# Attention output kept in rows: sums gathered by DMA into a compact table, reciprocals spread back, product and residual on GpSimd

## The chip, the core and the metric

The kernel runs on one core of a Trainium2 chip. The metric is the time of one execution on the device in microseconds (us). A core has TensorE (PE; its weight loads are listed as PEld), VectorE (DVE), ScalarE (ACT), GpSimd (POOL) and SyncE (SP), each with an instruction stream of its own that runs in order, and 16 DMA engines that all streams share. Streams wait for each other by semaphores.

## What is computed

For 32 batches of 128 x 512 the reference adds a cross-attention of 8 heads to `x`, and then a feed-forward layer with two experts, of which each row takes one:

```python
qh = _layernorm(x).reshape(b * h, d // h, m)          # heads split the 128 rows: 16 rows a head
qk = jnp.einsum('bdm,bdn->bmn', qh, kh) * scale       # 512 x 512 a head
ret = jnp.einsum('bmn,bcn->bcm', softmax(qk), vh)     # kh = vh = ctx_2048
x = x + ret.reshape(b, c, m)
...
top_idx = argmax(softmax(x_flat @ w_router.T))        # 4096 rows, one of 2 experts each
x = x + ffn(_layernorm(x))                            # 512 -> 2048 -> 512, leaky square between
```

## The kernel before

**Two phases.** In the first a software pipeline takes one batch per iteration, `it` = -3 to 32. In the second the 4096 rows, sorted by expert, go through the experts. The change touches the first phase alone.

**An iteration** has eight steps `s`, and a step has four places `j` and an end place (written (s, j) below). At each place TensorE issues a pair of matmuls: `shift` writes scores of the present batch into one of three `a_bank`s for ScalarE, which takes the exponential (`exps`, L739); `score` writes scores of a later batch into one of four `v_bank`s for VectorE, which takes the row maximum (`maximum`, L1185). Once in a step comes `product` (L940), exponentials times values, with columns of ones beside the values so that the sums of the exponentials come out too. Four products make half an output (four heads) in the single `o_bank`. A bank is filled again only when its reader is done, so TensorE can be three banks ahead of ScalarE and four ahead of VectorE, and since its stream is in order, a wait on one holds back the other.

**The extra work** stands at fixed places, set by hand in tables (`V_MORE`, `A_MORE`, `PRODUCT_AT`) and in the streams: transposes on TensorE, copies on ScalarE (`queries`, `key_parts`, `query_parts`, `take_weights`, `o_evac`, `next_values`), splitting into high and low parts on GpSimd. `o_evac(it, 0)` at the end of step 3 empties `o_bank`, and `product` of step 4 waits for it (`o_moved0`).

**The attention output before.** Each half is copied to `o_sb` (64 partitions of output and 64 of sums, in groups of 32), transposed on TensorE (L898, at (6, 0) and at (0, 1) of the next iteration), divided on VectorE (`norm`, L1174 and L1176), transposed back (L979, at (2, 4)), and added to the input on VectorE (`residual`, L1194). Then follow `row_stats` (3, 1), `row_moments` (3, 4), `difference` (4, 2) with the router's weights (L1209), `choose` (4, 3), the rank matmuls on TensorE at (6, 2), which wait for `choose` (`one_done`), `ranks` on ScalarE, `place` on GpSimd, and a scatter of the rows by an indirect DMA.

Of the kernel before, what the change touches and what calls it, by code (L numbers as in the profile page):

```python
# [5 lines left out]
ALU = mybir.AluOpType  # L6
# [16 lines left out]
def build_program(nc, x, ctx, w_router, w_fc, w_proj, out):  # L23
# [38 lines left out]

    up_t = nc.dram_tensor("up_t", (NE, HB, P, 2 * KC * P), F32, kind="Internal").ap()
# [14 lines left out]
    with ExitStack() as outer:  # L78
# [46 lines left out]
        o_norm = sb("o_norm", [P, NCH, D], F32)  # L125
        rsum = sb("rsum", [P, NCH, GH], F32)
# [90 lines left out]
        rsum_done = [sem("rsum_done0"), sem("rsum_done1")]  # L217
# [53 lines left out]
        V_MORE = {0: 1, 2: 4, 4: 3, 6: 0}  # L271
        A_MORE = {1: 1, 3: 4, 5: 1, 6: 2}
        PRODUCT_AT = (3, 4, 3, 3, 2, 1, 2, 2)
# [18 lines left out]
        def v_exists(it, s, j):  # L292
            return has(score_unit(it, s, j)[0]) if j < MORE else has(it + {0: -1, 2: -1, 4: 1, 6: 0}[s])

        def a_exists(it, s, j):
            return has(quad(it, s)[0]) if j < MORE else has(it + {1: 0, 3: 0, 5: 3, 6: -1}[s])
# [28 lines left out]
        def v_slot(it, s, j):  # L325

            if drained(it, s):
                n = DRAIN_V.index((it, s, j))
                return drain_v_bank[n % 2], v_through(*(DRAIN_V[n - 2] if n >= 2 else LAST_MAXIMUM))
            n = V_ORDER.index((s, j))  # L330
            return v_bank[n % len(v_bank)], filled(V_ORDER, v_exists, it, n - len(v_bank) + 1)
# [88 lines left out]
        def _(sp):  # L420
# [26 lines left out]
            def step(it, r):  # L447
# [151 lines left out]
        def _(pool):  # L599
# [26 lines left out]
            def values(it, b, g, slot):  # L626

                wait(pool, pv_done, NQ * (b - 1) + NCH * (g + 1))
                pool.wait_ge(a_read, a_through(it - 1, 5, MORE))
                pool.tensor_copy(  # L630
                    vt[:, g, :, :, 0:DH],
                    vt_next[:, slot, :].rearrange("p (c d h) -> p c h d", d=DH, h=GH)[:, :, 2 * g:2 * g + 2, :],
                ).then_inc(v_half[g], 1)
# [10 lines left out]

            def place(it, b, slot_r):


                pool.wait_ge(a_read, a_through(it, 6, MORE))
# [18 lines left out]
            def step(it, r):  # L667
# [16 lines left out]
                if has(it - 1):  # L684
                    power(row[:, last, M + 1:M + 2], row[:, last, M + 1:M + 2], ve2, mv2_done, ve2_done, rstd2_done, it - 1)
# [39 lines left out]
        def _(sc):  # L725
# [16 lines left out]
            def step(it, r):  # L742
# [7 lines left out]
                for s in range(NQ):  # L750
                    if s == 2 and has(b):
                        key_parts(it, b)
# [10 lines left out]
                    if s == 6 and has(it - 1):  # L763
# [5 lines left out]
                    if s == 7 and has(it):  # L769
                        o_evac(it, 1)  # L770
                    exps(it, s, range(2, GH))
                    if s == 3 and has(it):
                        o_evac(it, 0)
                        take_weights(it, s)
# [37 lines left out]
            def o_evac(b, g):  # L812
                sc.wait_ge(pv_done, NQ * b + NCH * (g + 1))

                if not isinstance(b, int) or b > 0:
                    sc.wait_ge(v_filled, v_through(b, 0, MORE) if g else v_through(b - 1, 6, MORE))
# [75 lines left out]
        def _(pe):  # L892
# [51 lines left out]
            def more_for_scalar(it, s):  # L944
# [14 lines left out]
                if s == 6:  # L959
# [6 lines left out]
            def more_for_vector(it, r, s):  # L966
# [5 lines left out]
                if s == 0:  # L972
                    pe.wait_ge(o_moved[1], it)
                    transposed(o_sb[:, 1, :], bank, v_filled)
                if s == 2:

                    pe.wait_ge(v_read, v_through(it, 0, MORE))
                    for k in range(NCH):
                        last = nc.tensor.transpose(bank[:, k * P:(k + 1) * P], o_norm[:, k, :], ident[:, :])  # L979
                    last.then_inc(v_filled, 1)  # L980
# [5 lines left out]
                if s == 6:  # L986
                    pe.wait_ge(o_moved[0], it + 1)
                    transposed(o_sb[:, 0, :], bank, v_filled)
# [145 lines left out]
        def _(dve):  # L1134
            nc.vector.memset(vt[:, :, :, :, DH:2 * DH], 1.0).then_inc(v_const, 1)
# [30 lines left out]
            def norm(it, s, b, g):  # L1166

                dve.wait_ge(v_filled, v_through(it, s, MORE))
                if s == 0:
                    dve.wait_ge(v_read, v_through(it - 1, 6, MORE))  # L1170
                elif b > 0:
                    dve.wait_ge(v_read, v_through(it, 0, MORE))
                got = v_slot(it, s, MORE)[0][:, :].rearrange("p (j h r) -> p j h r", j=NCH, h=GH)
                nc.vector.reciprocal(rsum[:, :, :], got[:, :, :, DH]).then_inc(rsum_done[g], 1)  # L1174
                dve.wait_ge(rsum_done[g], b + 1)
                nc.vector.tensor_tensor(  # L1176
                    o_norm[:, :, g * GH * DH:(g + 1) * GH * DH].rearrange("p j (h r) -> p j h r", h=GH),
                    got[:, :, :, 0:DH], rsum[:, :, :].unsqueeze(3).to_broadcast([P, NCH, GH, DH]),
                    ALU.mult).then_inc(v_read, 1)
# [8 lines left out]
            def residual(it, b, r):  # L1188

                dve.wait_ge(v_filled, v_through(it, 2, MORE))  # L1190
                dve.wait_ge(res_loaded, 16 * (b + 1))
                if not isinstance(b, int) or b >= RING:
                    dve.wait_ge(scattered, 16 * (b - RING + 1))
                nc.vector.tensor_tensor(row[:, r, 0:M], v_slot(it, 2, MORE)[0][:, :], x_res[:, :],  # L1194
                                        ALU.add).then_inc(v_read, 1)

            def row_stats(it, b, r):

                dve.wait_ge(v_read, v_through(it, 2, MORE))
# [20 lines left out]
            def step(it, r):  # L1220
                b, last, lr = it + 3, it - 1, (r + 2) % RING
                for s in range(NQ):
                    for j in range(NCH + 1):
                        if (s, j) == (0, 0) and b:
# [3 lines left out]
                        if (s, j) == (0, 1) and b:  # L1228
# [16 lines left out]
                        if (s, j) == (6, 0) and has(it):  # L1245
                            norm(it, s, it, 0)
# [185 lines left out]
```

## Time and profile before

| | |
|---|---|
| median of 3 runs | 1635.32 us (1633.42 to 1635.44) |
| the profiled execution | 1635.68 us; its span, first to last instruction, 1634.0 us |
| PE, DVE, ACT, POOL busy over the span | 96%, 63%, 57%, 28% |
| mean granted TensorE clock | 0.99 of full speed |
| DMA | 306.93 MB, mean 188 GB/s |

Shares over the whole span mix the two phases: the first ends about halfway. TensorE's busy time contains modelled ends of pipelined matmuls. What an iteration costs is read from timelines, from start to start.

### The profile page before, as it was taken

How to read it: one execution, taken by the hardware profiler on the slowest of the kernel's cores; microseconds unless marked ns; L12 is line 12 of the kernel's file. 1: busy time of each engine (PE TensorE's matmuls, PEld its weight loads, DVE VectorE, ACT ScalarE, POOL GpSimd, SP SyncE). 2: the span in 40 equal slices, each digit the busy share in tenths (PEclk: the TensorE clock that was granted, in tenths of full speed). 3: DMA queues.
4: the chain of work that ended last, by engine and by line, in shares of the span. 5: the costliest groups of instructions: out<-in, count | busy, mean ns of one | idle time of the engine just before them, and what ended most of it. 6: DMA issues, size and time to landing. Idle time of an engine off the chain costs nothing. (4 is left out here: it accounts for less than half of the span.)

```text
span 1634.0 us, 25146 instructions
## 1 busy us (share of the span) xinstructions
PE 1567.3 (96%) x8340; PEld 957.4 (59%) x8340; DVE 1035.0 (63%) x1887; ACT 932.4 (57%) x1752; POOL 451.0 (28%) x817
## 2 busy tenths in 40 slices
PE   5999999999999999999949999999999999999997
PEld 2444444444444444444327877888888888888885
DVE  7899999999999999999623233233333323333322
ACT  2788888888888888888823323333333333333332
POOL 4354554554554554554420000010100001010100
PEclk9999999999999999999979999999999999999999
DMA  4455545546656656645346657676666766666640
GB/s 149 146 169 172 184 164 177 184 160 207 208 172 209 209 169 211 209 167 182 96 162 235 265 195 262 207 214 208 210 211 187 224 193 212 210 211 184 211 142 26
DMA packets 156944, 306.93 MB, mean 188 GB/s; under 512 B 12241, under 2 KB 49105, under 8 KB 156049
## 3 DMA queue, kind: packets, MB, share of 16 engines
q1 hardware_dynamic: 151536, 288.21, 54.3%
q0 software_dynamic: 5280, 17.11, 2.6%
q8 instruction: 69, 1.13, 0.3%
q14 instruction: 59, 0.48, 0.1%
HBM read 202.18 MB, written 50.92 MB: 155 GB/s over the span
## 5 line engine op out<-in xcount | busy, mean ns | idle before, releaser
L1185 DVE TENSOR_REDUCE maxes<-v_bank 128x1 f32<-128x512 f32 x1024 | 633.7, 676 | 6.8 <-PE v_bank L911 5.3
L739 ACT ACTIVATE probs<-a_bank 128x512 f32<-128x512 f32 x1007 | 537.9, 606 | 117.0 <-PE a_bank L926 110.7
L911 PE MATMUL v_bank<-kst,qst 64*128 64x512 f32 x1024 | 417.8, 478 | 13.1 <-DMA qst<-pad_row 8.5
L926 PE MATMUL a_bank<-qst,kst 64*128 64x512 f32 x1007 | 375.8, 450 | 6.5 <-ACT probs L739 6.5
L926 PEld LDWEIGHTS a_bank<-qst,kst 64*128 64x128 f32 x1007 | 167.5, 186 | 286.3 <-ACT probs L739 192.2
L1335 DVE TENSOR_TENSOR leaky<-v_bank,half_h 128x512 f32<-128x512 f32 x132 | 91.2, 691 | 338.2 <-ACT half_h L845 338.1
L845 ACT ACTIVATE half_h<-v_bank 128x512 f32<-128x512 f32 x132 | 78.9, 598 | 383.1 <-PE v_bank L1072 334.1
L940 PE MATMUL o_bank<-probs,vt 128*32 128x512 f32 x2048 | 273.7, 606 | 5.7 <-ACT probs L739 5.0
L716 POOL DMA_INDIRECT out<-rows_in x33 | 34.7, 1051 | 751.2 <-DVE rows_in L1359 745.7
L1093 PE MATMUL a_bank<-w_buf,act_t 128*128 128x512 f32 x864 | 223.4, 397 | 0.0
L911 PEld LDWEIGHTS v_bank<-kst,qst 64*128 64x128 f32 x1024 | 178.7, 189 | 52.9 <-DVE maxes L1185 34.5
L1072 PE MATMUL v_bank<-f_even,w_buf 128*128 128x512 f32 x768 | 189.3, 396 | 0.0
L1093 PEld LDWEIGHTS a_bank<-w_buf,act_t 128*128 128x128 f32 x864 | 161.0, 188 | 38.0
L1346 DVE TENSOR_TENSOR act_t<-act,act_t 128x512 fp32r<-128x512 f32 x112 | 77.5, 692 | 144.4 <-ACT act_t L863 144.4
L1072 PEld LDWEIGHTS v_bank<-f_even,w_buf 128*128 128x128 f32 x768 | 144.3, 188 | 35.0
L1072 PE MATMUL v_bank<-f_single,w_buf 128*128 128x512 f32 x576 | 142.2, 396 | 0.0
L852 ACT ACTIVATE act<-leaky 128x512 f32<-128x512 f32 x132 | 83.4, 632 | 100.3 <-DVE leaky L1335 100.3
L1072 PEld LDWEIGHTS v_bank<-f_single,w_buf 128*128 128x128 f32 x576 | 108.3, 188 | 26.2
L642 POOL TENSOR_TENSOR w_parts<-w_raw,w_parts 128x512 fp32r<-128x512 f32 x64 | 82.0, 1282 | 5.3
L940 PEld LDWEIGHTS o_bank<-probs,vt 128*32 128x32 f32 x2048 | 41.3, 108 | 69.5 <-ACT probs L739 36.9
L863 ACT ACTIVATE act_t<-act 128x512 fp32r<-128x512 f32 x112 | 70.9, 633 | 3.5
L1093 PE MATMUL v_bank<-w_buf,act_t 128*128 128x512 f32 x240 | 69.4, 397 | 0.0
(133 smaller groups left out, 1525.0 us busy)
## 6 DMA issues: line engine op xcount, KB each, us to landing
w_buf<-up_t SPq DMA_DIRECT2D x120, 512.0 KB, 4.2
w_buf<-down_t SPq DMA_DIRECT2D x120, 512.0 KB, 4.2
kst<-kparts SPq DMA_DIRECT2D x96, 256.0 KB, 4.8
qst<-qparts SPq DMA_DIRECT2D x96, 256.0 KB
up_t<-w_parts SPq DMA_DIRECT2D x32, 512.0 KB, 3.9
down_t<-w_parts SPq DMA_DIRECT2D x32, 512.0 KB, 4.7
w_buf<-up_t SPq DMA_DIRECT2D x6, 2048.0 KB, 11.5
w_buf<-down_t SPq DMA_DIRECT2D x6, 2048.0 KB, 10.4
```

The costliest lines, as they stand in the source:

```text
L642: pool.tensor_tensor(w_parts[w][:, LO, :, :], w_raw[w][:, :, :], w_parts[w][:, HI, :, :].bitcast(F32), ALU.subtract).then_inc(w_split[w], 1)
L739: nc.scalar.activation(probs[:, q % 4, j, :], a_slot(it, s, j)[0][:, :], ACT.Exp, scale=SCALE).then_inc(a_read, 1)
L845: nc.scalar.activation(half_h[:, u % 2, :], t_slot(entry)[0][:, :], ACT.Copy, scale=0.5).then_inc(half_done, 1)
L852: nc.scalar.activation(act[:, u % 2, :], leaky[:, u % 2, :], ACT.Square).then_inc(act_done, 1)
L911: nc.tensor.matmul(bank[:, :], qst[top:top + HALF, slot, hp, c * P:(c + 1) * P], kst[top:top + HALF, slot, hp, :], start=True, stop=True). ...
L926: nc.tensor.matmul(bank[:, :], kst[top:top + HALF, slot, hp, c * P:(c + 1) * P], qst[top:top + HALF, slot, hp, :], start=True, stop=True). ...
L940: last = nc.tensor.matmul(o_bank[32 * hh:32 * hh + 32, :], vt[:, g, 2 * c + hh % 2, hh // 2, :], probs[:, q % 4, hh, :], start=(c == 0), s ...
L1072: last = nc.tensor.matmul(bank[:, :], weights[:, n % STREAM, w, k, :], features(q)[:, a, k, :], start=(k == 0 and (w, a) == (HI, HI)), sto ...
L1093: last = nc.tensor.matmul(y_bank[tile % len(y_bank)][:, :], act_t[:, u % ACTS, a, t * P:(t + 1) * P], weights[:, n % STREAM, w, :], start= ...
L1185: nc.vector.reduce_max(maxes[:, score_slot(r, s), n:n + 1], v_slot(it, s, j)[0][:, :], AX.X).then_inc(v_read, 1)
L1335: nc.vector.tensor_tensor(leaky[:, u % 2, :], t_slot(entry)[0][:, :], half_h[:, u % 2, :], ALU.max).then_inc(t_read, 1)
L1346: nc.vector.tensor_tensor(act_t[:, u % ACTS, LO, :], act[:, u % 2, :], act_t[:, u % ACTS, HI, :].bitcast(F32), ALU.subtract).then_inc(a_lo ...
```

## The change

The values and the columns of ones are interleaved, so that in `o_sb` every even partition is output and every odd one holds a sum. No transposes and no `norm` are left. ScalarE's own stream issues six DMAs an iteration: `send` (after each half) takes four rows of sums to the compact table `o_den` (128 x 32) and the 64 output rows to `row`; `store_reciprocals` takes the table, after one VectorE `reciprocal`, to memory; `spread_reciprocals` brings it back as `o_scale` (128 x 512), each head's row on 16 partitions. GpSimd multiplies and adds the residual (`scale_rows`), and VectorE's statistics wait for that. `difference` and `choose` move from step 4 to steps 6 and 7, the rank matmuls from (6, 2) to (7, 2), and GpSimd waits for the difference before its next copy.

```diff
-        V_MORE = {0: 1, 2: 4, 4: 3, 6: 0}
-        A_MORE = {1: 1, 3: 4, 5: 1, 6: 2}
-        PRODUCT_AT = (3, 4, 3, 3, 2, 1, 2, 2)
+        V_MORE = {4: 3}
+        A_MORE = {1: 1, 3: 4, 5: 1, 7: 2}
+        PRODUCT_AT = (4, 4, 4, 3, 3, 4, 3, 2)
...
-                    if it > 0:
-                        sp.wait_ge(v_read, v_through(it, 2, MORE))
+                    wait(sp, summed, it)
                     sp.dma_start(x_res[:, :], x[it]).then_inc(res_loaded, 16)
...
+            def scale_rows(b, slot_r):
+
+                pool.wait_ge(scale_loaded, 16 * (b + 1))
+                pool.wait_ge(o_sent[0], 32 * (b + 1))
+                pool.wait_ge(o_sent[1], 32 * (b + 1))
+                pool.tensor_tensor(row[:, slot_r, 0:M], row[:, slot_r, 0:M], o_scale[:, :], ALU.mult).then_inc(scaled, 1)
+                pool.wait_ge(scaled, b + 1)
+                pool.wait_ge(res_loaded, 16 * (b + 1))
+                pool.tensor_tensor(row[:, slot_r, 0:M], row[:, slot_r, 0:M], x_res[:, :], ALU.add).then_inc(summed, 1)
...
+                if has(it - 1):
+                    scale_rows(it - 1, last)
+                if has(it):
+                    split_weights(it, 1)
+                if has(it - 1):
+                    power(row[:, last, M + 1:M + 2], row[:, last, M + 1:M + 2], ve2, mv2_done, ve2_done, rstd2_done, it - 1)
+                    pool.wait_ge(ldiff_done, it)
                 if has(it + 1):
                     values(it, it + 1, 0, (r + 1) % RING)
-                if has(it):
-                    split_weights(it, 1)
...
                     exps(it, s, range(1))
+                    if s == 0 and has(it - 1):
+                        send(it - 1, 1)
                     if s == 1 and has(it):
                         take_weights(it, s)
                     if s == 2 and has(b):
-                        queries(it, b)
+                        key_parts(it, b)
+                    if s == 2 and has(it - 1):
+                        store_reciprocals(it - 1)
+                    if s == 3 and has(it - 1):
+                        spread_reciprocals(it - 1)
+                    if s == 4 and has(it):
+                        send(it, 0)
...
+            def send(b, g):
+
+                half = slice(g * HALF, (g + 1) * HALF)
+                sc.wait_ge(o_moved[g], b + 1)
+                wait(sc, rec_stored, 16 * b)
...
+                nc.scalar.dma_start(o_den[half, :], o_sb[1:P:32, g, :]).then_inc(o_sent[g], 16)
+                nc.scalar.dma_start(row[half, b % RING, 0:M], o_sb[0:P:2, g, :]).then_inc(o_sent[g], 16)
...
-                        if (s, j) == (0, 1) and has(last):
-                            norm(it, s, last, 1)
...
-                            if (s, j) == (2, 4):
-                                residual(it, last, lr)
-                            if (s, j) == (3, 1):
+                            if (s, j) == (1, 3):
+                                reciprocals(last)
+                            if (s, j) == (5, 3):
                                 row_stats(it, last, lr)
-                            if (s, j) == (3, 4):
+                            if (s, j) == (6, 1):
                                 row_moments(last, lr)
-                            if (s, j) == (4, 2):
+                            if (s, j) == (6, 2):
                                 difference(last, lr)
-                            if (s, j) == (4, 3):
+                            if (s, j) == (7, 0):
                                 choose(last, lr)
...
-                        if (s, j) == (6, 0) and has(it):
-                            norm(it, s, it, 0)
```

ScalarE's stream from step 2 to step 4, before (`kparts`, `qf` and `qparts` are the parts of the next keys and queries, `w_raw` weights, `o_sb` the first output half):

```order
L795 ACTIVATE kparts<-c_in 128x512 [waits k_stacked,c_loaded]
L739 ACTIVATE probs<-a_bank 128x512 [waits pv_done,a_filled]
L788 ACTIVATE qf<-x_in,bias,rstd 128x512 [waits q_lo_done,x_loaded,bias1_done]
L739 ACTIVATE probs<-a_bank 128x512 [waits a_filled] x3
L800 ACTIVATE qparts<-qf 128x512 [waits q_stacked,q_done]
L739 ACTIVATE probs<-a_bank 128x512 [waits pv_done,a_filled]
L739 ACTIVATE probs<-a_bank 128x512 [waits a_filled] x3
L817 ACTIVATE o_sb<-o_bank 128x512 [waits v_filled,pv_done]
L808 ACTIVATE w_raw<-a_bank 128x512 [waits w_split1,a_filled]
L739 ACTIVATE probs<-a_bank 128x512 [waits pv_done,a_filled]
L739 ACTIVATE probs<-a_bank 128x512 [waits a_filled] x3
```

And of the change, from the store of the reciprocals in step 2:

```order
L812 DMA rec_rows<-o_den 128x32 [waits scale_loaded,rec_done]
L753 ACTIVATE probs<-a_bank 128x512 [waits a_filled] x3
L845 ACTIVATE qparts<-qf 128x512 [waits q_stacked,q_done]
L753 ACTIVATE probs<-a_bank 128x512 [waits pv_done,a_filled]
L819 DMA o_scale<-rec_rows 128x1x512 [waits scaled,rec_stored]
L753 ACTIVATE probs<-a_bank 128x512 [waits a_filled] x3
L853 ACTIVATE w_raw<-a_bank 128x512 [waits w_split1,a_filled]
L861 ACTIVATE o_sb<-o_bank 128x512 [waits o_sent0,pv_done]
L753 ACTIVATE probs<-a_bank 128x512 [waits pv_done,a_filled]
L805 DMA o_den<-o_sb 64x1x32 [waits scattered,rec_stored,o_moved0]
L806 DMA row<-o_sb 64x512
L753 ACTIVATE probs<-a_bank 128x512 [waits a_filled] x3
```

The copy of the output half now stands behind the copy of the weights, and four DMAs stand between the exponentials; the two of the other `send` stand in step 0.

TensorE's stream in step 6 before, around the rank matmuls (`to_one` is VectorE's choice for each row):

```order
L926 MATMUL a_bank<-qst,kst 128x512 [waits a_read]
L911 MATMUL v_bank<-kst,qst 128x512 [waits v_read]
L962 MATMUL a_bank<-to_one,upper 128x1 [waits a_read,one_done]
L963 MATMUL a_bank<-to_one,ones 128x1
L940 MATMUL o_bank<-probs,vt 32x512 [waits a_read]
L940 MATMUL o_bank<-probs,vt 32x512 x3
```

The same piece of the change, now in step 7:

```order
L970 MATMUL a_bank<-qst,kst 128x512 [waits a_read]
L955 MATMUL v_bank<-kst,qst 128x512 [waits v_read]
L1006 MATMUL a_bank<-to_one,upper 128x1 [waits a_read,one_done]
L1007 MATMUL a_bank<-to_one,ones 128x1
L984 MATMUL o_bank<-probs,vt 32x512 [waits a_read]
L984 MATMUL o_bank<-probs,vt 32x512 x3
```

The neighbours are the same, but on VectorE `choose` stood at (4, 3), seven places ahead of this wait, and stands now at (7, 0), two places ahead of it.

## Rows read from the trace of the kernel before

**Rows 1.** Busy time in one stretch: length, PE, PEld, DVE, ACT, POOL, clock, DMA, GB/s

```profile
300.00:400.00 100.00, 98.70 (x634) 41.77 (x634) 99.39 (x188) 84.97 (x168) 52.59 (x98) 1.00 0.54 182
```

**Rows 2.** Timeline of VectorE: start, us, engine, line, operation, shapes, count

```profile
402.78 0.68 DVE L1194 TENSOR_TENSOR row<-v_bank,x_res 128x512 f32<-128x512 f32 x1
...
420.81 6.63 DVE L1185 TENSOR_REDUCE maxes<-v_bank 128x1 f32<-128x512 f32 x11
427.35 0.68 DVE L1194 TENSOR_TENSOR row<-v_bank,x_res 128x512 f32<-128x512 f32 x1
427.95 0.68 DVE L1185 TENSOR_REDUCE maxes<-v_bank 128x1 f32<-128x512 f32 x1
...
432.19 1.68 DVE L1209 SCALAR_TENSOR_TENSOR weighted<-row,wdiff 128x512 f32<-128x512 f32 x1
...
437.96 0.23 DVE L1174 RECIPROCAL rsum<-v_bank 128x16 f32<-128x16 f32 x1
...
438.57 5.00 DVE L1185 TENSOR_REDUCE maxes<-v_bank 128x1 f32<-128x512 f32 x8
```

**Rows 3.** Groups in 200 to 700 us: count, busy us, mean ns, idle before

```profile
L739 ACT ACTIVATE probs<-a_bank 128x512 f32<-128x512 f32 x653 | 348.4, 606 | 70.6 <-PE a_bank L926 66.4
...
L1209 DVE SCALAR_TENSOR_TENSOR weighted<-row,wdiff 128x512 f32<-128x512 f32 x20 | 33.4, 1668 | 0.0
```

**Rows 4.** Timeline of ScalarE, same iteration; in brackets the idle time before

```profile
425.15 0.80 ACT L788 ACTIVATE qf<-x_in,bias,rstd 128x512 f32<-128x512 f32 x1
425.86 1.56 ACT L739 ACTIVATE probs<-a_bank 128x512 f32<-128x512 f32 x3
427.29 0.65 ACT L800 ACTIVATE qparts<-qf 128x512 fp32r<-128x512 f32 x1
427.81 2.25 ACT L739 ACTIVATE probs<-a_bank 128x512 f32<-128x512 f32 x4
429.95 0.59 ACT L817 ACTIVATE o_sb<-o_bank 128x512 f32<-128x512 f32 x1
430.43 0.60 ACT L808 ACTIVATE w_raw<-a_bank 128x512 f32<-128x512 f32 x1
...
439.58 2.06 ACT L739 ACTIVATE probs<-a_bank 128x512 f32<-128x512 f32 x4 [1.01 <-PE a_bank L926]
```

**Rows 5.** Timeline of TensorE, same iteration

```profile
430.69 1.07 PE L940 MATMUL o_bank<-probs,vt 128*32 128x512 f32 x8
...
437.91 0.18 PE L962 MATMUL a_bank<-to_one,upper 128*128 128x1 bf16 x1
...
438.04 1.06 PE L940 MATMUL o_bank<-probs,vt 128*32 128x512 f32 x8
439.04 0.50 PE L926 MATMUL a_bank<-qst,kst 64*128 64x512 f32 x1
```

**Rows 6.** Timeline of GpSimd around VectorE's difference at 432.19

```profile
432.04 1.28 POOL L688 TENSOR_TENSOR qparts<-qf,qparts 128x512 fp32r<-128x512 f32 x1
433.26 1.20 POOL L630 COPY vt<-vt_next 128x256 f32<-128x256 f32 x1
```

**Rows 7.** Timeline of VectorE: a difference with GpSimd idle beside it

```profile
798.79 0.75 DVE L1209 SCALAR_TENSOR_TENSOR weighted<-row,wdiff 128x512 f32<-128x512 f32 x1
```

**Rows 8.** Timeline of SyncE: what issuing one DMA takes of its stream

```profile
436.68 0.58 SPq L491 DMA_DIRECT2D x_res<-in_x  x1
...
769.23 0.43 SPq L528 DMA_DIRECT2D wst<-in_L_ffn_w_fc  x1
```

**Rows 9.** DMA issues in 400 to 450 us: size, median us to landing

```profile
x_in<-in_x SPq DMA_DIRECT2D x2, 256.0 KB, 3.2
...
wst<-in_L_ffn_w_proj SPq DMA_DIRECT2D x2, 256.0 KB, 6.6
```

**Rows 10.** The end of the first phase: last output copy, last row statistics

```profile
829.67 0.60 ACT L817 ACTIVATE o_sb<-o_bank 128x512 f32<-128x512 f32 x1 [1.19 <-PE o_bank L940]
...
833.33 0.69 DVE L1200 BATCH_NORM_STATS2 stats<-row 128x6 f32<-128x512 f32 x1
```

More of the change, by code:

```diff
@@ L124, in build_program @@
         o_sb = sb("o_sb", [P, NG, M], F32)
-        o_norm = sb("o_norm", [P, NCH, D], F32)
-        rsum = sb("rsum", [P, NCH, GH], F32)
+        o_scale = sb("o_scale", [P, M], F32)
+        o_den = sb("o_den", [P, H * NCH], F32)
         row = sb("row", [P, RING, ROW], F32)
@@ L292, in v_exists @@
         def v_exists(it, s, j):
-            return has(score_unit(it, s, j)[0]) if j < MORE else has(it + {0: -1, 2: -1, 4: 1, 6: 0}[s])
+            return has(score_unit(it, s, j)[0]) if j < MORE else has(it + {4: 1}[s])
         def a_exists(it, s, j):
-            return has(quad(it, s)[0]) if j < MORE else has(it + {1: 0, 3: 0, 5: 3, 6: -1}[s])
+            return has(quad(it, s)[0]) if j < MORE else has(it + {1: 0, 3: 0, 5: 3, 7: -1}[s])
         def filled(order, exists, it, place):
@@ L330, in v_slot @@
             n = V_ORDER.index((s, j))
-            return v_bank[n % len(v_bank)], filled(V_ORDER, v_exists, it, n - len(v_bank) + 1)
+            return v_bank[(it * len(V_ORDER) + n) % len(v_bank)], filled(V_ORDER, v_exists, it, n - len(v_bank) + 1)
         def a_slot(it, s, j):
@@ L683, in step @@
                                        ALU.subtract).then_inc(k_lo_done, 1)
-                if has(it - 1):
-                    power(row[:, last, M + 1:M + 2], row[:, last, M + 1:M + 2], ve2, mv2_done, ve2_done, rstd2_done, it - 1)
                 if has(b):
@@ L751, in step @@
                     if s == 2 and has(b):
-                        key_parts(it, b)
+                        queries(it, b)
                     if s == 3 and has(b):
@@ L762, in step @@
                     exps(it, s, range(1, 2))
-                    if s == 6 and has(it - 1):
+                    if s == 7 and has(it):
+                        o_evac(it, 1)
+                    if s == 7 and has(it - 1):
                         sc.wait_ge(a_filled, a_through(it, s, MORE))
@@ L768, in step, with store_reciprocals, spread_reciprocals @@
                                              ACT.Copy).then_inc(a_read, 1)
-                    if s == 7 and has(it):
-                        o_evac(it, 1)
                     exps(it, s, range(2, GH))
                     if s == 3 and has(it):
+                        take_weights(it, s)
                         o_evac(it, 0)
-                        take_weights(it, s)
+            def send(b, g):
+                half = slice(g * HALF, (g + 1) * HALF)
+                sc.wait_ge(o_moved[g], b + 1)
+                wait(sc, rec_stored, 16 * b)
+                if b >= RING:
+                    sc.wait_ge(scattered, 16 * (b - RING + 1))
+                nc.scalar.dma_start(o_den[half, :], o_sb[1:P:32, g, :]).then_inc(o_sent[g], 16)
+                nc.scalar.dma_start(row[half, b % RING, 0:M], o_sb[0:P:2, g, :]).then_inc(o_sent[g], 16)
+            def store_reciprocals(b):
+                sc.wait_ge(rec_done, b + 1)
+                wait(sc, scale_loaded, 16 * b)
+                nc.scalar.dma_start(rec_rows.rearrange("h (k n) -> (h k) n", n=H * NCH),
+                                    o_den[:, :]).then_inc(rec_stored, 16)
+            def spread_reciprocals(b):
+                sc.wait_ge(rec_stored, 16 * (b + 1))
+                wait(sc, scaled, b)
+                nc.scalar.dma_start(o_scale[:, :], rec_rows.unsqueeze(1).to_broadcast([H, DH, M])).then_inc(scale_loaded, 16)
             def next_values(it, r, b):
@@ L813, in o_evac @@
                 sc.wait_ge(pv_done, NQ * b + NCH * (g + 1))
-                if not isinstance(b, int) or b > 0:
-                    sc.wait_ge(v_filled, v_through(b, 0, MORE) if g else v_through(b - 1, 6, MORE))
+                wait(sc, o_sent[g], 32 * b)
                 nc.scalar.activation(o_sb[:, g, :], o_bank[:, :], ACT.Copy).then_inc(o_moved[g], 1)
@@ L971, in more_for_vector @@
                 wait(pe, v_read, before)
[L972 to L980, printed above, removed]
                 if s == 4:
@@ L1164, in router, with reciprocals @@
                 dve.wait_ge(wdiff_ready, 1)
[L1166 to L1179, printed above, removed]
+            def reciprocals(b):
+                dve.wait_ge(o_sent[0], 32 * (b + 1))
+                dve.wait_ge(o_sent[1], 32 * (b + 1))
+                nc.vector.reciprocal(o_den[:, :], o_den[:, :]).then_inc(rec_done, 1)
             def maximum(it, r, s, j):
@@ L1186, in maximum @@
                                      AX.X).then_inc(v_read, 1)
[L1188 to L1195, printed above, removed]
             def row_stats(it, b, r):
-                dve.wait_ge(v_read, v_through(it, 2, MORE))
+                dve.wait_ge(summed, b + 1)
                 nc.vector.bn_stats(stats2[:, :], row[:, r, 0:M]).then_inc(stats2_done, 1)
@@ L1223, in step @@
                     for j in range(NCH + 1):
-                        if (s, j) == (0, 0) and b:
+                        if (s, j) == (0, 1) and b:
                             input_stats(b)
-                        if (s, j) == (0, 1) and has(last):
-                            norm(it, s, last, 1)
-                        if (s, j) == (0, 1) and b:
+                        if (s, j) == (0, 3) and b:
                             input_moments(b)
```

15 lines of the change are left out of this document (7 added, 8 removed).

## The prediction

> **What bounds the kernel now.** I read the busy times by stretch first. In the first phase VectorE is busy for 99.39 of 100 us, ScalarE for 85, GpSimd for 53 [rows 1]. TensorE shows 98.70, but its ends are modelled, so it is judged by who waits for it: in the groups ScalarE idles 66 us in 500 for TensorE [rows 3], and the timeline of ScalarE shows why: gaps of up to 1.01 us ahead of a run of exponentials [rows 4], which come when TensorE stands at a bank that VectorE has not read. So VectorE bounds the phase, and the others fit themselves to it. Next the timeline of VectorE gives an iteration: from one `residual` to the next, 427.35 - 402.78 = 24.57 us [rows 2]. The groups show 20 iterations in 500 us, which agrees (L1209, x20 [rows 3]). From the first steady iteration to the drain of the pipeline there are about 30 such iterations; what the change does to one counts 30 times.
>
> **The change on VectorE.** Durations here are from start to start, since ends overlap.
> - `maximum` stays: 11 in 427.35 - 420.81 = 6.54 us, 0.60 each [rows 2].
> - `norm` goes, twice: 438.57 - 437.96 = 0.61 each [rows 2], -1.22.
> - `residual` goes: 427.95 - 427.35 = 0.60 [rows 2].
> - The difference stays, but not its price. It takes 1.68 us where GpSimd works beside it on tiles in SBUF [rows 2, 6], 1668 ns on the mean [rows 3], and 0.75 us where GpSimd is idle [rows 7]. The change makes GpSimd wait for the difference and puts it behind GpSimd's large operations. If these are done by then, it costs 0.8 instead of 1.6: -0.8. If they are not, 0.
> - A reciprocal of 128x32 comes. Its nearest row is 0.23 for 128x16 [rows 2]; nothing to 0.4 for twice the size, I take 0.2.
>
> VectorE's own work falls from 24.57 to 24.57 - 1.22 - 0.60 - 0.8 + 0.2 = 22.15 us. TensorE loses twelve transposes an iteration, which bounded nothing.
>
> **What is given back.** With 2.4 us less on VectorE the others come close. Three terms:
>
> (a) *The rank matmuls.* They wait for `choose`, which VectorE now does only at (7, 0), with the banks of (7, 0) and (7, 1) behind it: 2 x 0.60 = 1.2 us of work. In TensorE's stream `product` and the pair of (7, 2) are queued behind this wait. From the rank matmul to the product 438.04 - 437.91 = 0.13, the product 439.04 - 438.04 = 1.00 [rows 5], from a pair to the start of its reader 439.58 - 439.04 = 0.54 [rows 4, 5], and the choice itself about 0.15: 1.8 us against 1.2. VectorE stands for 0.6 us an iteration. Before, seven places lay between, and this was hidden.
>
> (b) *ScalarE in steps 1 to 3.* An exponential takes 0.49 us (four in 2.06, less the overlapping end), a copy 430.43 - 429.95 = 0.48, `qparts` 0.52 (`kparts` the same), `qf` 425.86 - 425.15 = 0.71 [rows 4]. Steps 1, 2 and 3 hold 2.4, 3.2 and 3.4 us: 9.1, while VectorE has 12 maxima and the reciprocal there, 7.4. It gains 1.7 us on ScalarE. Four filled banks are 2.4 us of work, but half of that is the way round (read, pair, filled: 0.65 + 0.54), so 1.2 is absorbed, and 0.5 to 0.7 shows as a stand. Before, `residual` and the statistics (1.3 us) stood in these steps and covered it. I take 0.65.
>
> (c) *Six DMAs in ScalarE's stream.* No row shows a DMA issued there. SyncE's stream is taken for 0.58 us by one under load and for 0.43 near the phase's end [rows 8]. Bounds: nothing, if ScalarE works off instructions it already holds; 6 x 0.6 = 3.6 us, if it stands. I take that an instruction in flight (0.49) goes on beside the issue. A lone issue is then nearly covered, and so is the `send` of step 0, where ScalarE has slack. The `send` of step 4 has only one exponential between the copy it must wait for and itself: two issues of 0.43 to 0.6 less 0.49 leave 0.4 to 0.7, with `product` of step 4 late at the same place, since the copy it needs stands one copy (0.48) later than before, when it started 0.15 us after that copy's end (430.69 against 429.95 + 0.59) [rows 4, 5]. I take 0.5.
>
> An iteration: 22.15 + 0.6 + 0.65 + 0.5 = 23.9 us, 0.67 less; times 30, -20 us.
>
> By the Trainium skill (Advanced Engine Details and Errata, "Sequencer Loop" and "Engine Queue Depths") ScalarE's sequencer queues engine instructions, 8 deep, and others can be read and queued while a control instruction executes. No run here shows it. If a DMA issue counts as such a control instruction, (c) would be near zero.
>
> **The end of the phase.** The last output has no exponentials to hide behind. Before, 833.33 - 829.67 = 3.7 us lie between the last copy's start and the last `row_stats` [rows 10]. Now come the copy 0.6, two issues (1.0) and a landing, reciprocal 0.2, a store and a load with a landing each, two GpSimd operations of 1.28 [rows 6]. A landing takes 3.2 us with 256 KB under load [rows 9], issue included; unloaded and smaller I estimate 2.3 to 3: 0.6 + 0.5 + 7.5 + 0.2 + 2.7 = 11.5 us, 8 later than before (6 to 10). TensorE stands already; the second phase starts that much later.
>
> **The sum.** Profiled execution 1635.68 - 20 + 8 = 1624 us. That execution lies 0.4 us above the median, so the same number holds for it.
>
> **What must hold: the chain of the rows.** `row_stats` on VectorE waits for GpSimd's sum, with 11 maxima and the difference queued behind it in steps 5 to 7. The spread is issued in step 3, 13 us after the iteration's first maximum at the latest; landing 3.2 to 6.6 us [rows 9] (it shares the DMA engines with weights and inputs), GpSimd 2.7: its sum is there 5.9 to 9.3 us after the issue. VectorE reaches (5, 3) ten places and the shifts later, 7.5 to 8 us. Typical landings fit; the slowest come 1.5 us late. SyncE's load of `x_res` now waits for the sum as well, with the second weight store behind it; the stacks of keys and queries that follow are needed half an iteration later, so I price that at nothing, and at their 0.6 us issues if the cover goes.
>
> **The rivals.**
> - *Issues stand in full* (slower). ScalarE's work is 32 x 0.49 + 5 x 0.48 + 2 x 0.52 + 0.71 + 0.1 = 19.9 us; with 3.6 it is 23.5, and the standing falls in its full steps 2 to 4, not only in the slack ones: I reckon 0.3 to 0.4 more in each of steps 0, 2 and 3 than in my sum, so 24.9 an iteration, 30 x 0.33 + 8 = +18: 1654. The 8 us at the end set the point from which the change loses: 24.57 - 8 / 30 = 24.3 us an iteration, 0.4 above my forecast. For it: SyncE's rows. Against it: ScalarE has 3.5 us of idle time an iteration in the groups (70.6 in 20 iterations [rows 3]).
> - *Issues cost nothing*, the queue as above: 23.3 to 23.4 an iteration, -37 + 8: 1607; with (b) absorbed too, 22.75, 1589.
> - *The chain is late.* The `row_stats` wait costs 1 us an iteration on top: 24.9 or so, 1653. Landings near 6 us speak for it, typical ones of 3.2 against it.
> - *The difference stays contended*, since GpSimd's second weight split (1.28 us) is pushed behind the sum and runs into it: +0.8 an iteration, 1648. It needs a late chain as well, so it goes with that case.
>
> **Chances.** Forecast with its terms roughly as sized 0.42 (its own range 1608 to 1640, one in eight of it within 0.2% of before), cheap issues 0.20, issues in full 0.22, late chain with or without contention 0.16 (a fifth of it still near before). About 0.2%, or 3.3 us, is what a measurement of this kernel can tell from no change. Faster 0.57, same 0.11, slower 0.32. The range runs from 1594, where cheap issues and an absorbed (b) meet, to 1656, where a full price or a late chain ends.
>
> **What the profile of the change would show.** VectorE's start-to-start iteration near 23.9 and its busy share near 93%; L1223 at 0.75 us in the mean (1.6 would mean contention); idle ahead of the maximum of (7, 2), 0.6 us, put down to TensorE; ScalarE gaps around the `send` of step 4 of half a microsecond, and none around the others; no idle ahead of `row_stats`; the last `row_stats` 11 us behind the last copy. I am wrong if ScalarE stands at every issue, or if the wait for the sum shows in each iteration.

## The result, and the profile after

The changed kernel takes 1654.12 us (median of 4 runs, 1649.81 to 1662.14) against 1634.37 (1632.59 to 1635.44, 4 runs beside it): ratio 1.0128 [1.0086, 1.0170]. It is slower; 1624.0 and "faster" were forecast. The profiled execution took 1656.13 us. Line numbers moved: exponentials L753, maxima L1208, difference L1223, reciprocal L1202, row statistics L1214, `send` L805 and L806, store L812, spread L819.

Busy shares by stretch of the kernel after (columns as in [rows 1]):

```profile
100.00:200.00 100.00, 92.70 (x595) 34.43 (x593) 93.06 (x175) 85.69 (x171) 61.91 (x110) 1.00 0.60 198
...
400.00:500.00 100.00, 88.77 (x558) 33.10 (x550) 86.56 (x165) 80.83 (x160) 57.81 (x104) 1.00 0.63 204
```

VectorE starts at the forecast 93% and drops to 86.6%: the phase has two halves. The granted clock is 1.00 over 100 to 500 us, and 0.97 and 0.98 in the two hundreds behind that. The mean iteration, from the start of one difference to the next, is 24.28 us over the first 11 and 26.01 over the next 16, against 24.59 before in both. The later stretch is the one in which SyncE also loads a 512 KB block of the second phase's weights per iteration (L500). Timelines of VectorE, first one iteration of the early half, then the place of the reciprocal in the late half (brackets: idle time before, and its releaser):

```profile
230.01 1.89 DVE L1208 TENSOR_REDUCE maxes<-v_bank 128x1 f32<-128x512 f32 x3 [0.32 <-PE v_bank L955]
...
234.16 1.29 DVE L1208 TENSOR_REDUCE maxes<-v_bank 128x1 f32<-128x512 f32 x2 [0.45 <-PE v_bank L955]
235.36 0.68 DVE L1214 BATCH_NORM_STATS2 stats<-row 128x6 f32<-128x512 f32 x1
...
237.81 0.74 DVE L1223 SCALAR_TENSOR_TENSOR weighted<-row,wdiff 128x512 f32<-128x512 f32 x1
...
241.58 1.89 DVE L1208 TENSOR_REDUCE maxes<-v_bank 128x1 f32<-128x512 f32 x3 [0.56 <-PE v_bank L955]
...
247.73 0.35 DVE L1202 RECIPROCAL o_den<-o_den 128x32 f32<-128x32 f32 x1
```

```profile
418.49 2.45 DVE L1208 TENSOR_REDUCE maxes<-v_bank 128x1 f32<-128x512 f32 x4
423.14 0.35 DVE L1202 RECIPROCAL o_den<-o_den 128x32 f32<-128x32 f32 x1 [2.20 <-DMA row<-o_sb]
```

The difference takes 0.74 us instead of the 1.68 of [rows 2]; nothing is idle ahead of the statistics. I put the three gaps of the early half down to the work of steps 2 and 3 on ScalarE (0.32), the `send` of step 4 (0.45) and the rank matmuls (0.56). But at 423.14 VectorE stood 2.20 us for a DMA. ScalarE's timeline shows both ends of it:

```profile
415.71 0.56 ACTq L805 DMA_DIRECT2D o_den<-o_sb  x1
415.88 0.63 ACT L753 ACTIVATE probs<-a_bank 128x512 f32<-128x512 f32 x1
416.30 0.79 ACTq L806 DMA_DIRECT2D row<-o_sb  x1
...
423.89 1.58 ACT L753 ACTIVATE probs<-a_bank 128x512 f32<-128x512 f32 x3 [1.02 <-DVE o_den L1202]
...
427.24 0.62 ACTq L819 DMA_DIRECT2D o_scale<-rec_rows  x1
427.91 1.57 ACT L753 ACTIVATE probs<-a_bank 128x512 f32<-128x512 f32 x3 [1.27 <-PE a_bank L970]
```

`send` gives its two DMAs one semaphore, and the reciprocal, which reads only the sums, waits for both: for the 128 KB of rows issued at 416.30 too, there 6.8 us later (423.14). SyncE has issued a 512 KB load and six stacks of 256 KB ahead of and beside them:

```profile
410.29 0.96 SPq L500 DMA_DIRECT2D w_buf<-up_t  x1
411.48 2.34 SPq L462 DMA_DIRECT2D kst<-kparts  x3
413.91 2.63 SPq L467 DMA_DIRECT2D qst<-qparts  x3
```

ScalarE, whose store waits for the reciprocal, then stands as well. Waits of the kernel after in 200 to 700 us (total, times, longest):

```profile
DVE maxes L1208 <- PE v_bank L955: 34.4, 66, 1.7
DVE o_den L1202 <- DMA row<-o_sb: 21.8, 15, 2.6
ACT probs L753 <- issue: 14.7, 23, 0.7
```

The end of the phase, ScalarE and then VectorE, to compare with [rows 10]:

```profile
844.10 0.60 ACT L861 ACTIVATE o_sb<-o_bank 128x512 f32<-128x512 f32 x1 [1.19 <-PE o_bank L984]
```

```profile
848.02 0.35 DVE L1202 RECIPROCAL o_den<-o_den 128x32 f32<-128x32 f32 x1 [6.42 <-DMA row<-o_sb]
857.19 0.69 DVE L1214 BATCH_NORM_STATS2 stats<-row 128x6 f32<-128x512 f32 x1 [8.82 <-POOL row L654]
```

The last copy comes 14.4 us later than before (844.10 against 829.67), and 13.1 us instead of 3.7 follow it: 23.9 us in all. The iterations make 11 x -0.31 + 16 x 1.42 = 19.3 of it; the filling and emptying of the pipeline around them give 4.9 of that back ahead of the last copy. What follows `row_stats` got 3.4 us shorter (1656.13 - 857.19 against 1635.68 - 833.33).

### The profile page after: what moved, and what is told of

It reads as the page before. It is cut to its first block and busy times, and to the rows that moved or that the text cites. A ratio compares the mean times of both kernels' runs of the same rounds, so it can differ in the third digit from the quotient of the medians.

```text
span 1654.4 us, 24535 instructions
## 1 busy us (share of the span) xinstructions
PE 1519.9 (92%) x7956; PEld 898.9 (54%) x7956; DVE 974.2 (59%) x1759; ACT 928.3 (56%) x1752; POOL 517.2 (31%) x881
## 5 line engine op out<-in xcount | busy, mean ns | idle before, releaser
L1208 DVE TENSOR_REDUCE maxes<-v_bank 128x1 f32<-128x512 f32 x1024 | 642.4, 679 | 57.2 <-PE v_bank L955 53.3
L753 ACT ACTIVATE probs<-a_bank 128x512 f32<-128x512 f32 x1008 | 540.8, 615 | 104.6 <-PE a_bank L970 61.8
L955 PE MATMUL v_bank<-kst,qst 64*128 64x512 f32 x1024 | 422.6, 482 | 23.1 <-DVE maxes L1208 14.1
L970 PE MATMUL a_bank<-qst,kst 64*128 64x512 f32 x1008 | 408.1, 467 | 16.6 <-ACT probs L753 9.2
L970 PEld LDWEIGHTS a_bank<-qst,kst 64*128 64x128 f32 x1008 | 174.4, 186 | 357.6 <-ACT probs L753 262.7
L651 POOL TENSOR_TENSOR row<-row,o_scale 128x512 f32<-128x512 f32 x32 | 40.8, 1276 | 115.3 <-DMA o_scale<-rec_rows 115.3
```

The lines of the kernel that those rows point to most:

```text
L753: nc.scalar.activation(probs[:, q % 4, j, :], a_slot(it, s, j)[0][:, :], ACT.Exp, scale=SCALE).then_inc(a_read, 1)
L955: nc.tensor.matmul(bank[:, :], qst[top:top + HALF, slot, hp, c * P:(c + 1) * P], kst[top:top + HALF, slot, hp, :], start=True, stop=True). ...
L970: nc.tensor.matmul(bank[:, :], kst[top:top + HALF, slot, hp, c * P:(c + 1) * P], qst[top:top + HALF, slot, hp, :], start=True, stop=True). ...
L1208: nc.vector.reduce_max(maxes[:, score_slot(r, s), n:n + 1], v_slot(it, s, j)[0][:, :], AX.X).then_inc(v_read, 1)
```

## Experiments

The theory: the reciprocal's wait for the rows, priced nowhere in the prediction, took what the change gained. The rivals were the other terms: DMA issues, the rank matmuls, the contended difference. Below, "iterations" are the means over the first 11 and the next 16.

**Own semaphores.** The changed kernel, with a semaphore for each DMA of `send`:

```diff
...
-                dve.wait_ge(o_sent[0], 32 * (b + 1))
-                dve.wait_ge(o_sent[1], 32 * (b + 1))
+                dve.wait_ge(den_sent[0], 16 * (b + 1))
+                dve.wait_ge(den_sent[1], 16 * (b + 1))
```

> The change, with a semaphore of their own for the two copies of sums, so that VectorE's reciprocal waits for the 8 KB of sums and no longer for the 64 output rows issued behind them. Late landing theory: the 16 iterations in which a weight block is loaded ahead lose 1.4 us each before the reciprocal, because the rows land only 6 to 7 us after their issue behind the stacks and the block; the sums are issued 0.6 us earlier and are small, so most of that wait goes: 10 to 20 us less than the change, 1634 to 1644. Rival, the DMA issues on ScalarE are what costs: their number is the same, so the time stays within 3 us of the change.

Measured: 1632.54 us (10 runs), ratio to before 0.9996 [0.9983, 1.0009]; iterations 24.20 and 24.54. The waits in 200 to 700 us:

```profile
DVE maxes L1210 <- PE v_bank L957: 30.1, 74, 0.9
DVE o_den L1204 <- DMA o_den<-o_sb: 6.7, 8, 1.1
```

21.6 us are back by which wait the reciprocal has, with every DMA and issue kept. That settles the cause of the slower time. A part of it came by way of TensorE's clock: here it is granted 1.00 over 100 to 800 us, while in the kernel after it was 0.50 at 532.8 to 536.2, for instance, after a wait of 1.70 us at the reciprocal (525.07) and with TensorE's matmuls held up for 1.46 us (531.30). Own semaphores don't yet bring the forecast gain.

**No preload.** The changed kernel; the 16 loads of L500 issued behind the last iteration instead.

> The change, with the 16 loads of weight blocks into w_buf taken out of iterations 12 to 27 and issued after the last iteration, so that the total pays for them there (up to 16 x 512 KB, some 20 us more) and only the iteration counts. Late landing theory: iterations 12 to 27 take 24.2 us as iterations 0 to 11 do (26.0 in the change), with no wait before the reciprocal. Rival, what slows the second half is something else (ScalarE's issues, the clock): they stay near 26.

Measured: iterations 24.18 and 24.36, the last difference at 831.36 us instead of 858.13, and waits of the reciprocal of 2.4 us in 400 to 700 where they were 17.6. The time, 1650.13 us (one run), hardly moved, since the second phase now waits for its weights: 818.8 us follow the last difference, 798.0 in the kernel after. So the late landing needs that load beside it.

**Product first.** In the changed kernel the product of step 7 is issued one place earlier, ahead of the rank matmuls and of their wait for `choose`, and no longer between them and the pair of (7, 2).

```diff
-        PRODUCT_AT = (4, 4, 4, 3, 3, 4, 3, 2)
+        PRODUCT_AT = (4, 4, 4, 3, 3, 4, 3, 1)
```

> The change, with the product of step 7 one place earlier, ahead of the rank matmuls instead of behind them. Rank wait theory: behind the wait for VectorE's choice stand then only the rank matmuls and the pair, 0.14 + 0.13 + 0.54 = 0.8 us against 1.2 us of work, so the 0.56 us of idle time before the maximum of (7, 2) goes; 0.5 us x 28 iterations = 14 us less than the change at most, 7 or so if the late reciprocals hide half of it. Rival, VectorE's idle time there only moves to the next place where ScalarE is late: within 3 us of the change.

Measured: 1655.11 us, ratio 1.0120 [1.0103, 1.0137]; iterations 24.08 and 26.0. The idle time at (7, 2), 0.56 us, is gone, but 0.20 us an iteration is all that is won of it: the rest turns up elsewhere. In the time the rival holds.

**The hold alone.** The kernel before, in which only GpSimd waits for the difference, ahead of its query parts:

```diff
+                    pool.wait_ge(ldiff_done, it)
```

> The kernel before, with one line of the change: GpSimd waits for VectorE's weighted difference before it goes on to the query's low part. Contention theory: the difference falls from 1.66 to 0.75 us in every iteration, VectorE bounds the phase, so 0.9 x 28 = 25 us less than before, 1609. Rival, what GpSimd then does 1 us later (query parts, values, weights) is waited for, or another engine bounds at once: between 1625 and 1635.

Measured: 1610.12 us (1608.30 to 1610.22), ratio 0.9852 [0.9836, 0.9869]: the best of all versions. Its group, to compare with [rows 3]:

```profile
L1210 DVE SCALAR_TENSOR_TENSOR weighted<-row,wdiff 128x512 f32<-128x512 f32 x21 | 15.6, 742 | 0.0
```

1668 - 742 = 0.93 us, and the iteration fell by 0.93, to 23.66. VectorE stays 99.4% busy: in a stream without gaps, what one operation loses the iteration loses too. GpSimd stands 19.1 us in 20 iterations for it, and VectorE waits for none of it.

**Send later.** Own semaphores, and the `send` of step 4 put behind that step's fourth exponential.

> The change with the semaphore of its own, and the send of step 4 moved behind that step's last three exponentials. Issue theory: where the stream holds exponentials between the copy it must wait for and the DMAs, the two issues run beside them; the 0.68 us of idle time of ScalarE in step 4 goes, and VectorE's 0.45 us behind it: 0.3 to 0.5 us x 28 = 8 to 14 us less than with the semaphore alone (1632.5), 1619 to 1625. Rival, ScalarE is idle there because TensorE is late, whatever the place of the DMAs: within 3 us of 1632.5, or more, since the first half of the output leaves 2 us later.

Measured: 1641.83 us, ratio 1.0056 [1.0040, 1.0073]; iterations 24.47 and 24.83. Slower: the hole moved with the pair, and VectorE now stands 0.54 us one place later (236.35), where it had stood 0.45.

**The three together** (own semaphores, send later, product first).

> As the last, with the product of step 7 ahead of the rank matmuls too. If the stands of steps 4 and 7 are separate, their gains add (0.2 us an iteration came from the product alone): 23.6 us an iteration, 1614 to 1620. If VectorE's idle time moves to another place each time, it stays at the time of the last kernel, within 3 us.

Measured: 1644.04 us, ratio 1.0065 [1.0048, 1.0082]; iterations 24.36 and 24.87. It follows the run ahead of it.

**Not apart.** Own semaphores; GpSimd does the second weight split after the statistics' small operations, without waiting for the difference.

> The change with the semaphore of its own, and GpSimd no longer kept out of the weighted difference: the second weight split (0.61 + 1.28 us) stands behind the power and does not wait for VectorE. Contention theory: the difference takes 1.3 to 1.7 us instead of 0.74, and the iteration 0.6 to 0.9 us more than 24.2: 1649 to 1660. Rival, VectorE has idle time of 1.8 us an iteration by now, so that a slower difference is absorbed: within 3 us of 1632.5.

Measured: 1751.39 us, ratio 1.0729 [1.0706, 1.0753]; iterations 25.41 and 30.96. For contention it says nothing, since the difference still takes 0.745 us. The late split made SyncE's weight store late, which waits for it (L527: 78.6 us in 17 iterations, against 6.2 in 20 in the kernel after), and with it the stacks of keys and queries behind it, for which ScalarE then stands:

```profile
SPq L527 <- POOL w_parts L644: 78.6, 17, 4.8
```

```profile
309.99 0.63 ACT L845 ACTIVATE qparts<-qf 128x512 fp32r<-128x512 f32 x1 [1.51 <-DMA qst<-pad_row]
```

```profile
387.73 0.63 ACT L840 ACTIVATE kparts<-c_in 128x512 fp32r<-128x512 f32 x1 [4.18 <-DMA kst<-kparts]
```

This is the chain that I had priced at nothing. For the change as it is the price was right, as ScalarE never waits for the stacks there in the steady iterations; it has no room for the 5 us or so by which this edit puts the split further behind the sum. TensorE's granted clock (the column ahead of the last two) falls as well, and the wait comes first: it is still 1.00 while ScalarE stands its 4.18 us, and 0.50 from 387.7 on.

```profile
380.00:387.50 7.50, 4.82 (x33) 1.55 (x31) 5.42 (x10) 3.55 (x7) 3.22 (x6) 1.00 1.03 359
387.70:397.70 10.00, 8.31 (x35) 3.16 (x35) 4.65 (x8) 6.83 (x14) 3.88 (x4) 0.50 0.34 119
600.00:700.00 100.00, 81.78 (x445) 29.64 (x445) 69.81 (x130) 66.58 (x129) 47.27 (x80) 0.82 0.56 179
```

**No hold.** Own semaphores, without GpSimd's wait for the difference.

> Built on the kernel in which the reciprocal waits for its own 8 KB only (1632.5 us; iterations of 24.20 and 24.54 us). One line goes: GpSimd's wait for VectorE's difference in front of its copy of the value parts. My theory (the 0.74 us of the difference comes from GpSimd being idle there, which this wait brings about): the copy now runs beside the difference wherever GpSimd reaches it early, so the difference takes more than 0.74 us on the mean, up to the 1.67 of the kernel before. Half of it is what I expect, 1.0 to 1.3 us, and iterations 0.2 to 0.5 us longer: 1639 to 1648 us. The rival (GpSimd is late in its chain anyway, and the order of its work alone keeps it away from the difference): the difference stays at 0.74 to 0.8 us, and the time at 1631 to 1634 us.

Measured: 1632.78 us, ratio 0.9993 [0.9983, 1.0003]; the difference stays at 743 ns. My expectation failed, the rival holds: GpSimd is done with its 128x512 operations (at 234.69) before the moments reach it, so in the steady iterations it is the place in the stream that keeps the two apart. Only its copy of 128x256 now meets the last 0.3 us of the difference; the difference does not get longer by it, and the copy takes 0.81 us instead of 0.63:

```profile
236.60 0.74 DVE L1224 SCALAR_TENSOR_TENSOR weighted<-row,wdiff 128x512 f32<-128x512 f32 x1
```

```profile
237.03 0.81 POOL L632 COPY vt<-vt_next 128x256 f32<-128x256 f32 x1
```

In the drain of the kernel after, where the difference does meet a 128x512 operation, the price is there. VectorE, then GpSimd:

```profile
839.92 1.48 DVE L1223 SCALAR_TENSOR_TENSOR weighted<-row,wdiff 128x512 f32<-128x512 f32 x1
```

```profile
839.58 1.27 POOL L643 TENSOR_TENSOR w_parts<-w_raw,w_parts 128x512 fp32r<-128x512 f32 x1
```

**Two spare issues, in step 2 and in step 6.** Own semaphores, and each iteration two DMAs of 16 KB that nothing reads:

```diff
...
+                        for n in range(2):
+                            wait(sc, spared[n], 16 * it)
+                            nc.scalar.dma_start(spare[n], ident[:, 0:32]).then_inc(spared[n], 16)
...
```

> Built on the kernel in which the reciprocal waits for its own 8 KB only (1632.5 us; iterations of 24.20 and 24.54 us). Two more DMAs of 16 KB each (the identity's first 32 columns, stored to spare memory that nothing reads) are issued back to back on ScalarE in step 2 of every iteration, ahead of the spread of step 3; step 2 is one of its full steps. They cost no engine anything but their issues. My theory (a second issue behind another is not covered, and in a full step its time is VectorE's): 0.4 to 0.7 us an iteration, 12 to 21 us in all: 1644 to 1654 us. A rival (ScalarE holds instructions queued ahead, issues in a row cost nothing): 1631 to 1635 us. A second rival (issues stand in full at 0.32 to 0.56 us each): 0.9 to 1.1 us an iteration, 1660 us and more.

> The same two spare DMAs as in the run ahead of it, but issued in step 6, in which ScalarE has nothing but exponentials. My theory (the price of an issue is set by the slack of the step in which it stands): ScalarE catches up within the step or the next, no maximum waits for it, and the time stays within 4 us of 1632.5. The rival (an issue costs VectorE the same wherever it stands): the same time as in the run ahead, 1644 us or more.

Measured: in step 2 1651.64 us, ratio 1.0114 [1.0097, 1.0131], iterations 24.80 and 25.04; in step 6 1634.99 us, ratio 0.9998 [0.9986, 1.0010], iterations 24.31 and 24.70. The same two issues cost 19.1 us in a step where ScalarE is full, and 2.5, within the spread of the runs, in a slack one. In step 2, on ScalarE, and the stand that follows on VectorE a little later:

```profile
227.70 0.66 ACT L847 ACTIVATE kparts<-c_in 128x512 fp32r<-128x512 f32 x1
227.71 1.05 ACTq L784 DMA_DIRECT2D spare<-ident  x2
228.81 1.58 ACT L756 ACTIVATE probs<-a_bank 128x512 f32<-128x512 f32 x3 [0.45 <-PE a_bank L980]
```

```profile
232.43 0.69 DVE L1218 TENSOR_REDUCE maxes<-v_bank 128x1 f32<-128x512 f32 x1 [0.52 <-PE v_bank L965]
```

**Pairs split.** Own semaphores, and in steps 0 and 4 one exponential stands between the sums' issue and the rows':

```diff
...
+                    if s == 0 and has(it - 1):
+                        send_rows(it - 1, 1)
+                    if s == 4 and has(it):
+                        send_rows(it, 0)
...
```

> Built on the kernel in which the reciprocal waits for its own 8 KB only (1632.5 us; iterations of 24.20 and 24.54 us). In steps 0 and 4 the two issues of a send no longer stand behind one another: the sums go where they went, the rows one exponential later. My theory (the exponential that runs while an issue waits its turn covers one issue, and the second of a pair is the one that nothing covers): ScalarE's idle time of 0.68 us behind the pair falls to 0.1 to 0.2 us in each of the two steps, the iteration by 0.2 to 0.5 us, and the time to 1617 to 1628 us. The rival (an issue starts only when the instruction ahead of it has started, and the next one waits for the issue's end, so each issue leaves a hole of its own): the holes add up to the same 0.6 to 0.7 us, and the time stays at 1630 to 1636 us.

Measured: 1618.55 us (1613.58 to 1623.19), ratio 0.9914 [0.9891, 0.9938]; iterations 23.80 and 23.99. The pair in step 4, first in the kernel after, then here:

```profile
230.52 0.60 ACT L753 ACTIVATE probs<-a_bank 128x512 f32<-128x512 f32 x1
230.66 0.55 ACTq L805 DMA_DIRECT2D o_den<-o_sb  x1
231.25 0.51 ACTq L806 DMA_DIRECT2D row<-o_sb  x1
231.80 2.06 ACT L753 ACTIVATE probs<-a_bank 128x512 f32<-128x512 f32 x4 [0.68 <-issue]
```

```profile
225.86 0.60 ACT L754 ACTIVATE probs<-a_bank 128x512 f32<-128x512 f32 x1
226.00 0.55 ACTq L808 DMA_DIRECT2D o_den<-o_sb  x1
226.60 0.60 ACT L754 ACTIVATE probs<-a_bank 128x512 f32<-128x512 f32 x1
226.63 0.51 ACTq L815 DMA_DIRECT2D row<-o_sb  x1
227.19 1.61 ACT L754 ACTIVATE probs<-a_bank 128x512 f32<-128x512 f32 x3
```

The issues here start 0.03 to 0.14 us after the exponential ahead of them has started; others start even before it, as the one of the sums in step 0 of the kernel after (242.49, its exponential 242.65). The exponential behind an issue starts 0.04 to 0.05 us after the issue's end. An issue takes about as long as an exponential, so one fits under one exponential, and the second of a pair has nothing above it. VectorE's gap of 0.45 us behind step 4 (234.16 in the kernel after) is gone, which is the whole gain of the early half. In step 0 the rows' issue takes 1.09 us here (237.98), ScalarE still stands 0.46 us behind it, and VectorE has no gap in either version.

**Split and product first.**

> The kernel with own semaphores and split pairs (1618.6 us; iterations of 23.80 and 23.99 us), with one number changed besides: in step 7 the product of the weights is issued one place earlier, ahead of the pair of (7, 2), so that this pair no longer stands behind the wait for the choice and the product. My theory (the 0.56 us ahead of the maximum of (7, 2) is a stand of its own that nothing else absorbs, now that the send no longer stands in step 4): the iteration falls by 0.2 to 0.4 us, and the time to 1607 to 1614 us. The rival (the same work stands in the same place, and the idle time only moves to the next bank): 1616 to 1620 us, as it nearly was in the version with the late reciprocal.

Measured: 1617.39 us (1615.09 to 1619.21), ratio 0.9892 [0.9876, 0.9909]; iterations 23.52 and 24.13. The first 11 fell by 0.28, as the theory has it. The later 16 gained nothing; the reciprocal's wait in 400 to 700 us is 7.2 us here and 5.2 without the edit, and one iteration (from 375.0 us) took 27.5 us, without which the mean of the others is 23.9. The shorter iteration leaves the landing less time: this reading fits, and no run tests it. In the time the rival holds.

## Why the prediction was wrong

**The step that failed** is the sum of what is given back, which had (a), (b) and (c), and no term for the new reciprocal's own wait. My part on the chain of the rows looked for a late landing only where the chain ends, at `row_stats` (rightly at nothing there), and passed over the first place where it enters VectorE's stream. There all later maxima are queued behind, and ScalarE's store and spread too. It was worth 21.6 us: 1654.1 with it, 1632.5 without. My landings of 3.2 to 6.6 us [rows 9] would have shown it: from the rows' issue at 416.30 VectorE has 4.6 us of work to the reciprocal's place at 420.9. The late-chain rival's 1653 came near the time by another mechanism; issues in full, at 1654, would have lengthened all iterations alike.

**Also mis-sized.** With the wait mended an iteration takes 24.20 and 24.54, not 23.9. In the early half of that run (ten iterations), counted from start to start as in the forecast, VectorE stands 0.64 us ahead of the maximum of (7, 2), which is (a), forecast 0.6; 0.24, 0.18 and 0.41 ahead of those of (3, 0), (3, 3) and (4, 0), which I take for (b), 0.83 against 0.65; and 0.54 ahead of that of (5, 1), which is (c), forecast 0.5. (A gap in brackets reads about 0.09 less, as ends overlap.) So (b) is the term that was too small; no run isolates it. (c) was sized right: splitting the pairs takes its 0.54 down to 0.10 and brings 23.80 and 23.99. The `send` of step 0 is covered by slack, as I held: ScalarE stands there too (0.71 us at 244.00), against my sign of no other gap on it, but no maximum waits. The end cost 9.4 us instead of 8, and the excess was the shared semaphore's too. With its own, the last copy and the last row statistics stand 11.1 us apart, where I had 11.5:

```profile
820.91 0.60 ACT L863 ACTIVATE o_sb<-o_bank 128x512 f32<-128x512 f32 x1 [1.19 <-PE o_bank L986]
```

```profile
832.00 0.69 DVE L1216 BATCH_NORM_STATS2 stats<-row 128x6 f32<-128x512 f32 x1 [8.27 <-POOL row L655]
```

The lower end of the range, 1594, was said to be where cheap issues meet an absorbed (b), for which my own sum gave 1589.

**Right.** The difference at 0.74 us, and 0.93 us an iteration for it in the run that changes only that. VectorE's own work: its rows of an iteration add to 22.1 us (22.15 forecast). The rank matmuls as sized; moving the product won 0.1 to 0.3 us of them. The step-4 `send` as sized. Lone issues, the store at 0.32 and the spread at 0.62 us, leave ScalarE no idle time in the early half. No wait ahead of `row_stats` in the steady iterations looked at.

**On the rule of the queue.** The trace shows half of it. An issue starts while the exponential ahead still runs, or before it has started (242.49 against 242.65), so ScalarE's sequencer does run ahead. But the exponential behind the issues started at 231.80, when the second had ended (231.76). The Trainium skill (Advanced Engine Details and Errata, "Sequencer Loop") has it that other instructions can be read and queued while a control instruction executes; by that rule the issues were nearly free, 1607 us. The spare issues in step 2, 19.1 us for two, decide against that.

**What is left of the later half's loss** with own semaphores is 24.54 - 24.20 = 0.34 us an iteration. The sums still land late there: 4.5 us in 12 iterations (400 to 700 us), 0.37 each. In one of them 8 KB, issued at 413.83, were there at 419.76. **Open:** whether the six DMAs would do better in another engine's stream; that wasn't tried.

## What to carry to other kernels

List every wait that a change adds, at each engine it enters, and price the wait itself before what comes after it; a semaphore that two DMAs share makes a reader of the small one wait for the large one. DMAs issued from ScalarE's stream went best one at a time, each behind an instruction at least as long as the issue; a pair in a full step cost. And before rebuilding a chain, try the one line that gives part of its gain: the hold alone won 1.5% (1610.12 us), the whole change with both repairs 0.9% (1618.55 us), and 1.1% with the product first. The difference takes 0.74 us in both, so all else in the rebuilt chain, even repaired, seems to cost more than it saves; that is an argument, as no run of the rebuilt chain has the slow difference.

## What the runs showed of the hardware

- A DMA issued by ScalarE takes 0.32 us of its stream (16 KB table to memory), 0.51 to 0.56 (SBUF to SBUF) or 0.62 (the spread); the rows' issue in step 0 took longer at times, 0.87 us at 243.08 in the kernel after and 1.09 at 237.98 with the pairs split.
- Such an issue runs beside the instruction ahead of it, but the instruction behind it starts only when it has ended (231.76, then 231.80).
- 128 KB within SBUF were there 6.8 us after the issue with stacks and a 512 KB load beside them, and 8 KB took 5.9 us; 8 KB issued at 821.54, at the phase's end, were there at 823.38, after 1.8.
- VectorE's difference (two inputs in SBUF) takes 0.74 us alone and 1.67 beside GpSimd's 128x512 operation, 1.48 in the drain; a copy of 128x256 that meets its last 0.3 us does not lengthen it.
- In the run not apart, TensorE's granted clock was 1.00 (2.4 GHz) up to 387.5 us, with TensorE shown busy for 4.82 of the last 7.5 us and ScalarE standing 4.18 us for a DMA; from 387.7 to 397.7 it was 0.50 (1.2 GHz), and VectorE was busy for 4.65 of 10 us. At 600 to 700 it was 0.82 on the mean, with TensorE at 81.8%. Iterations went from 25.41 to 30.96 us.
